# The page loop of a routed feed-forward layer: the order of transpose, halving and combining across three engines

## What was changed

In the code, three loops get a new order.

- TensorE: the transposes of pages 0 and 1 stand ahead of the loop. In the turn for page `t`, the first layer of page `t` comes first, then the transpose of page `t+2`, then the second layer of page `t-2`.
- ScalarE: the copies of pages 0 and 1 stand ahead of the loop. In the turn for page `t` the gelu comes first, then the copy of page `t+2`.
- VectorE: the halvings of pages 0 and 1 stand ahead of the loop. In the turn for page `t`, the combining of page `t-2` comes first, then the lower half of the gelu of page `t`, then the halving of page `t+2`.

```diff
@@ tensor
             page_transpose(0)
+            page_transpose(1)
             for t in range(PAGES):
-                if t + 1 < PAGES:
-                    page_transpose(t + 1)
                 layer1(t)
+                if t + 2 < PAGES:
+                    page_transpose(t + 2)
                 if t >= 2:
                     layer2(t - 2)
                 if t + 1 < PAGES:
@@ scalar
             page_evacuate(0)
+            page_evacuate(1)
             for t in range(PAGES):
-                if t + 1 < PAGES:
-                    page_evacuate(t + 1)
                 gelu(t)
                 gelu_upper(t)
+                if t + 2 < PAGES:
+                    page_evacuate(t + 2)
@@ vector
             page_lower(0)
+            page_lower(1)
             for t in range(PAGES):
-                if t + 1 < PAGES:
-                    page_lower(t + 1)
-                gelu_lower(t)
                 if t >= 2:
                     combine(t - 2)
+                gelu_lower(t)
+                if t + 2 < PAGES:
+                    page_lower(t + 2)
```

## The program it belongs to

```
xn = layernorm(x) * gamma + beta
logits = xn @ Wr + br
top_vals, top_idx = top_k(logits, 2);  w = softmax(top_vals)
for e in range(8):
    h   = gelu(xn @ W1[e] + b1[e])          # 128 -> 256
    y_e = h @ W2[e] + b2[e]                 # 256 -> 128
    y  += y_e * w_full[..., e]
x = x + y
```

## Where the time went without the edit

| | us |
|---|---|
| median of 3 runs | 890.95 |
| lowest and highest run | 888.82 and 892.94 |
| the profiled execution | 889.91 |
| its span, first to last instruction | 888.1 |
| from the first matmul of page 0's first layer (689.55) to that of page 90 (870.94) | 181.4 |

### Its profile

One profiled execution on the slowest core, in us unless ns is written; L12 is line 12 of the kernel. 1 busy time (PEld: TensorE's weight loads), 2 busy tenths in 40 slices (PEclk: granted clock), 3 DMA queues, 4 the chain that ended last, 5 costly groups with the idle time before them and its releaser, 6 DMA issues.

```text
span 888.1 us, 23424 instructions
## 1 busy us (share of the span) xinstructions
PE 717.0 (81%) x7545; PEld 497.7 (56%) x7545; DVE 618.8 (70%) x3004; ACT 433.3 (49%) x1571; POOL 317.9 (36%) x481
## 2 busy tenths in 40 slices
PE   0995998888888888788888888898764899999993
PEld 0774665454444545454444444676651677777772
DVE  6334777777777777777777775567753678777873
ACT  1113565544444444445454543344430777777772
POOL 5700112232223222221211212166874355555553
PEclk9996555555555555555555555988965999999997
DMA  5992110111011110101111102544322233333330
GB/s 136 158 244 84 31 43 31 43 37 41 30 41 32 39 42 30 41 30 41 30 47 30 41 30 80 158 136 151 113 91 86 74 90 98 94 99 88 100 86 4
DMA packets 75407, 64.38 MB, mean 72 GB/s; under 512 B 8346, under 2 KB 72193, under 8 KB 75313
## 3 DMA queue, kind: packets, MB, share of 16 engines
q1 hardware_dynamic: 67713, 50.31, 21.7%
q0 software_dynamic: 5984, 12.74, 4.0%
q10 hardware_dynamic: 1642, 0.49, 0.3%
HBM read 37.94 MB, written 27.32 MB: 73 GB/s over the span
## 4 chain that ended last, share of the span: by engine, by line
PE 34%; DVE 28%; ACT 21%; issue 14%; POOL 0%; another core or an unknown queue 0%; DMA 0%; DVEq 0%; SPq 0%; POOLq 0%; ACTq 0%
PE pb L803 10%; DVE pb L1441 8%; ACT tanh_c L1115 5%; DVE h L1443 5%; ACT GC L1111 4%; ACT S L1113 3%; ACT ghi L1224 3%; PE pb L840 2%; ACT Gl L1218 2%; PE pb L866 2%; PE pb L998 2%; ACT adjT L1130 2%; PE pb L717 2%; PE pb L878 2%; DVE adjs L1416 1%
## 5 line engine op out<-in xcount | busy, mean ns | idle before, releaser
L803 PEld LDWEIGHTS pb<-h,vp 128*128 128x128 bf16 x3840 | 142.5, 106 | 191.5 <-DVE h L1443 188.5
L803 PE MATMUL pb<-h,vp 128*128 128x32 f16 x3840 | 171.8, 190 | 54.7 <-DVE h L1443 43.1
L681 POOL DMA_INDIRECT out<-outb,out_i x91 | 99.1, 1088 | 97.5 <-DVE outb L1626 67.9
L772 PE MATMUL pb<-xbuf,us 128*128 128x256 f32 x198 | 117.8, 701 | 0.0
L1111 ACT ACTIVATE GC<-pb 128x32 f32<-128x32 f32 x256 | 51.7, 202 | 129.9 <-PE pb L803 129.9
L1441 DVE TENSOR_TENSOR_SCAN pb<-S,GC 128x64 f32<-128x64 f32 x256 | 77.2, 302 | 32.6 <-ACT S L1113 18.5
L1115 ACT ACTIVATE tanh_c<-pb 128x32 f32<-128x32 f32 x256 | 50.7, 198 | 95.9 <-DVE pb L1441 95.9
L1614 DVE SCALAR_TENSOR_TENSOR glo<-Gl,pw,ghi 128x512 f16<-128x512 f32 x91 | 68.4, 751 | 41.4 <-ACT ghi L1224 39.5
L1443 DVE SCALAR_TENSOR_TENSOR h<-S,tanh_c 128x32 f16<-128x32 f32 x256 | 49.2, 192 | 67.7 <-ACT tanh_c L1115 67.7
L1218 ACT ACTIVATE Gl<-pb,pw 128x512 f32<-128x512 f32 x91 | 62.7, 689 | 37.4 <-PE pb L1000 28.2
L669 POOL DMA_INDIRECT xs_d<-stg,slot x64 | 62.6, 978 | 37.1 <-DVE slot L1552 18.8
(11 more groups left out here) (324 smaller groups left out, 1642.6 us busy)
## 6 DMA issues: line engine op xcount, KB each, us to landing
Xp<-xs_d SPq DMA_DIRECT2D x91, 130.0 KB
adjn<-in_adj SPq DMA_DIRECT2D x32, 256.0 KB, 2.7
x_d<-x2s SPq DMA_DIRECT2D x33, 128.0 KB, 1.8
y_d<-ys SPq DMA_DIRECT2D x33, 128.0 KB, 1.8
X<-in_x SPq DMA_DIRECT2D x4, 912.0 KB, 18.5
xs_d<-zrow SPq DMA_DIRECT2D x1, 3640.0 KB, 13.8
yr<-y_d SPq DMA_DIRECT2D x8, 256.0 KB
x2r<-x_d SPq DMA_DIRECT2D x8, 256.0 KB
```

The lines of the kernel that those rows point to most:

```text
L681: pool.indirect_dma_start(out_rows, bass.IndirectOffsetOnAxis(out_i[t % 4][:, 0:1], 0), outb[t % 4][:], None, bounds_check=B * T - 1, oob_ ...
L772: mm(o, us[:, q, :], xbuf[:], start=False, stop=False, skip_group_check=True)
L803: return mm(o, vp[p][:, q, :], h[:], start=False, stop=True, skip_group_check=True)
```

## Expected

The prediction took a ring through TensorE, ScalarE and VectorE, not one engine, to bound the kernel. Loop gain 14.8 us, less 1 for page loads, plus 1.1 at the end, gave 14.9 us: 876.0 us, range 867 to 886.

## Measured

Run time went down by 1.1%.

Four runs of the changed kernel took 876.15, 879.25, 884.9 and 893.7 us: median 882.08, against 891.95 before (four runs, one more than in the table above). The ratio is 0.989, 95% interval 0.985 to 0.993: 1.1% less. Forecast were 876.0 us and a range of 867 to 886. Sign and range hold; the gain is two thirds of the one forecast.

A forecast was written before the change was run, and what follows sets the result against it.

The forecast's parts named there:

- The ring: Page loop before the change: chain through TensorE, ScalarE and VectorE, 4.02 us for two pages, 0.65 of it the combining.
- The second ring: Changed page loop: first layer, transpose, second layer, combining, gelu's lower half, halving, next first layer; 3.65 us for two pages.
- three bounds: TensorE, delay from the first layer's last matmul to L1009 with the transpose between: 0.11, 0.21 or 0.27 us; 0.21 taken.
- the first rival: TensorE's pause before L1009 runs beside the transpose, so TensorE binds lower: 1.775 us a page, 870 us; chance 0.16.
- TensorE, 1.84 a page with 0.2 for the register load: TensorE in the page loop: four pages at 1.79 us plus 0.2 for a register load, 7.36 us.
- The second rival: TensorE's register load costs 0.59 us every fourth page: 1.94 us a page, 885 us; chance 0.16.
- No change by 81 ns a pair: TensorE bound by 24 weight-load and matmul pairs at about 81 ns, some 2.3 us; part of no change, chance 0.07.
- Page loads: Transposes in the loop may wait for their loads, with 3.3 us left for each: cost 0 to 2 us, 1 taken.
- The end: From page 90's first layer to the last scatter: 6.07 us instead of 7.13, a gain of 1.1 us.
- VectorE sees it 0.26 later: Second layer's last matmul to the combining on VectorE: 0.26 us, taken from the gelu's start after the first layer.
- the 0.88 us to the gelu: Page loop: the gelu on ScalarE starts 0.88 us after the start of the page's first layer.
- the slower case: A late page load holds up the transpose, then second layer, combining, gelu's lower half and next first layer: 897 us; chance 0.04.

The follow-up runs named there:

- transpose alone: Changed kernel with the combining put back behind the gelu's lower half, transposes, copies and halvings left two pages ahead: 895.86 us, ratio 1.006.
- the combine alone: Kernel before with only the combining moved ahead of the gelu's lower half, transpose left behind the second layer: 873.06 us; run again, 878.67 us.

## Afterwards

### Why the prediction was right, and where it was off

*The ring and the combine in it*: right. Back in the ring, the gain is gone (transpose alone); out of it, alone, it is all there.

*The second ring* (`ra` at 1.99 us, `glo` 2.64, halving 3.31, two pages 3.65): right. In the good rhythm `ra` starts at 1.99 and `glo` at 2.63 to 2.78, and without scatters two pages take 3.70. L1009 comes 0.27 behind the last L1000, which was the middle of three bounds, and the first rival (TensorE lower) falls. One page's first layer, its end, L1009, and VectorE's rows in its turn:

```profile
722.72 0.23 PE L998 MATMUL pb<-xT,w 128*128 128x128 f16 x1
...
723.34 0.22 PE L1000 MATMUL pb<-xT,w 128*128 128x128 f16 x1
...
723.61 0.28 PE L1009 MATMUL pb<-b2T,sel 48*128 48x256 bf16 x1
...
724.70 0.35 DVE L1625 SCALAR_TENSOR_TENSOR ra<-pb,Xp 128x128 f32<-128x128 f32 x1 [0.30 <-issue]
...
725.46 0.75 DVE L1616 SCALAR_TENSOR_TENSOR glo<-Gl,pw,ghi 128x512 f16<-128x512 f32 x1
```

*TensorE, 1.84 a page with 0.2 for the register load*: right, best seen in the combine alone. The second rival (0.59) falls. The clock stayed at 1.00 in all stretches shown, and in the whole page loop of the changed kernel's first profile.

*No change by 81 ns a pair*: falls, since 24 pairs and two longer matmuls took 1.77 us back to back for many pages. The Trainium skill (TensorE: Matmul & The Clock Gate, Back-to-back issue gap) gives about 81 ns a pair, sustained; the trace disagrees, with starts 0.056 us apart.

*Page loads*, 1 us of 0 to 2: 0.65 and 2.1 in two profiles. *The end*: 1.1 forecast, 17.16 to 16.48 us measured, 0.7: the last scatter starts 6.44 us after page 90's first layer, not 6.07, as VectorE was told of the last second layer 0.14 later and the scatter came 0.19 later behind its `outb`.

*The step that was mis-sized* is "VectorE sees it 0.26 later", and with it the 0.88 us to the gelu. I took the time from a matmul to its waiter as a constant of TensorE, from rows in which no scatter stood in the way. It was 0.5 to 0.65 for the gelu in the good rhythm (1.89 us a page instead of 1.84), so that `ghi` ended 2.6 to 2.7 us into the page and not at 2.36, level with the combine; and it was 1.08 for `ra` in the bad one (2.22). "GpSimd keeps its order; costs nothing" was the sentence that hid it: the order stayed, the time in the page did not. Of the rivals, the slower case named the right chain (what is late in front of the second layer holds up combine, `glo` and first layer) with the wrong culprit.

*My signs*: `ra` idle for L1015 and `glo` no longer for `ghi` came true; the idle time for `xT` did not fall, and that is what gave the second rhythm away. "Wrong if the period is above 1.9" came true as well: it was 2.02 us on the mean of the first profile's loop and 1.94 in the second's.

*Luck*: of the 13.8 us forecast for the loop, the profiled executions show 0.0 and 7.1, and in both the loop began over 4 us earlier, on code that is the same. That the median of four runs lies in the range is in part this, and in part how long the runs stayed in the good rhythm, which no term of the sum was about.

### What to carry to other kernels

When an edit moves work that ends in a GpSimd scatter, look at what else happens in the microsecond and a half behind that scatter's start; in these runs those who waited for TensorE there were told late, and no row of TensorE showed it. Read the delay from the start of a matmul to the start of its waiter page by page before taking it as a constant. And take a change apart before forecasting it as a whole: here one half was all of the gain.

### What the runs showed of the hardware that was not expected

- A scatter of 128 or of 64 rows held TensorE's completion signals, of those due from about 0.5 us after its start on, until mostly 1.3 to 1.45 us after it (behind the late scatter up to 3.0). Signals of ScalarE weren't held: in the good rhythm a `ghi` that ended 1.08 us after a scatter started, at 729.09, let `glo` start at 729.13, and in that profile 50 recorded updates for a `ghi` that ended 0.8 to 1.2 us after a scatter all came 0.01 us after its end. The Trainium skill (SBUF — State Buffer, Who interferes with whom) has TensorE wait on no other engine in SBUF; its matmuls didn't, their signals did. Through which path, the runs don't show.
- The 50th scatter of the loop started about 1.05 us late in every kernel with whole scatters, the 65th with halved ones.
- Behind the last scatter the program ended some ten microseconds later than behind plain stores (16.4 to 17.9 us after page 90's first layer, against 7.1 and 7.2).
